# Clearing the scratch tables of a graph kernel with eight wide transfers spread over the first groups of an edge pass

**Profile.** The page is one execution under the profiler, slowest core; times in us unless marked ns, Lnnn a source line. Parts: engine busy times, 40 slices in busy tenths (PEclk is TensorE's granted clock), DMA queues, the critical chain, the costliest instruction groups (busy, mean ns, idle before and its releaser), DMA issues. The chain is left out here.

```text
span 4457.7 us, 82826 instructions
## 1 busy us (share of the span) xinstructions
PE 3615.5 (81%) x18610; PEld 2194.8 (49%) x18610; DVE 2997.1 (67%) x7732; ACT 2100.7 (47%) x7925; POOL 2486.4 (56%) x1919
## 2 busy tenths in 40 slices
PE   4888853499989999999999999866878788388786
PEld 3666641244444444454454454334555555255554
DVE  8666641266656665666666566446888888599998
ACT  4444422254545545555555555225666666333332
POOL 2777760344434434443443443055888888688887
PEclk9999996699999999999999999668999999798988
DMA  2111113212222212221221222027999989500000
GB/s 52 28 28 28 29 40 99 77 48 53 58 51 54 58 48 51 55 55 48 57 57 50 52 59 52 27 58 188 195 197 200 200 192 201 98 15 15 14 0 19
DMA packets 419262, 324.24 MB, mean 73 GB/s; under 512 B 184001, under 2 KB 347468, under 8 KB 418717
## 3 DMA queue, kind: packets, MB, share of 16 engines
q1 hardware_dynamic: 298215, 204.53, 16.5%
q0 software_dynamic: 120752, 116.79, 14.5%
HBM read 215.36 MB, written 105.72 MB: 72 GB/s over the span
## 5 line engine op out<-in xcount | busy, mean ns | idle before, releaser
L1021 POOL DMA_INDIRECT room<-src_rows,room x416 | 404.8, 973 | 1119.8 <-DMA room<-in_order 845.7
L1230 ACT ACTIVATE room<-ps 128x164 f32<-128x164 f32 (+7 forms) x1105 | 430.8, 409 | 879.3 <-PE ps L1440 421.2
L1763 POOL DMA_INDIRECT aggs<-room x416 | 656.4, 1578 | 161.4 <-issue 80.1
L1075 DVE TENSOR_TENSOR room<-ps,room 128x512 f32<-128x512 f32 x520 | 329.0, 682 | 347.1 <-PE ps L1347 346.7
L1021 POOL DMA_INDIRECT room<-dst_rows,room x416 | 461.3, 1109 | 140.6 <-issue 140.6
L540 POOL DMA_INDIRECT in_order<-room x416 | 409.8, 985 | 217.6 <-issue 122.8
L1064 DVE SCALAR_TENSOR_TENSOR room<-ps,room 128x128 f32<-128x128 f32 (+1 forms) x1664 | 455.4, 335 | 109.7 <-PE ps L1364 85.3
L1364 PE MATMUL ps<-room 96*128 96x480 f32 x832 | 384.4, 584 | 1.4 <-DVE room L1064 1.4
L1280 ACT ACTIVATE room<-ps,room 128x32 f32<-128x32 f32 (+1 forms) x1664 | 328.9, 314 | 90.1 <-PE ps L1355 90.1
L2182 ACT ACTIVATE room<-ps 128x500 f32<-128x500 f32 (+1 forms) x350 | 169.9, 499 | 362.9 <-PE ps L2231 308.7
L1876 PE MATMUL ps<-room 128*128 128x352 f32 x832 | 325.3, 474 | 0.0
(11 more groups left out here) (298 smaller groups left out, 7785.2 us busy)
## 6 DMA issues: line engine op xcount, KB each, us to landing
room<-proj_rows SPq DMA_DIRECT2D x416, 272.0 KB
sums<-room SPq DMA_DIRECT2D x416, 82.0 KB
room<-in_order SPq DMA_DIRECT2D x208, 52.0 KB, 2.0
aggs<-room SPq DMA_DIRECT2D x4, 2109.4 KB
room<-aggs SPq DMA_DIRECT2D x20, 390.6 KB
proj_rows<-room SPq DMA_DIRECT2D x1, 7171.9 KB
in_order<-room POOLq DMA_INDIRECT x416, 2.1
room<-src_rows,room POOLq DMA_INDIRECT x416
```

The costliest lines, as they stand in the source:

```text
L1021: nc.gpsimd.indirect_dma_start(to[b][:, t * D:(t + 1) * D], None, table, bass.IndirectOffsetOnAxis(ap=e_pay[q][:, t, c:c + 1].bitcast(I32) ...
L1075: nc.vector.tensor_tensor(by_tile(prod[k]), ps[:, at:at + 2, 256 * half:256 * half + 256].rearrange("p b (i e) -> p b i e", i=2), by_tile( ...
L1230: nc.scalar.activation(out_, in_, ACT.Copy, scale=scale).then_inc(ev.sem, 1)
L1763: nc.gpsimd.indirect_dma_start(aggs[t], bass.IndirectOffsetOnAxis(ap=m_first[k.off % 4][:, t:t + 1], axis=0), m_msg[b][:, t, :], None, com ...
```

**Old kernel.**

| what | value |
|---|---|
| time, median of 3 runs | 4469.06 us (4467.81 to 4479.61) |
| profiled execution: own time, span | 4459.48 us, 4457.7 us |
| busy share of the span: TensorE, VectorE, GpSimd, ScalarE | 81%, 67%, 56%, 47% |
| first edge pass | from about 644 us to about 2800 us |
| clearing transfers | 7171.9 KB x1 (`proj_rows`), 2109.4 KB x4 (`aggs`) |
| granted TensorE clock, slices 7 and 8 of 40 (669 to 892 us) | 0.6 of full speed |
| granted TensorE clock, other slices of the first edge pass | mostly 0.9 |

**Task.**

```python
h = jnp.maximum(_layernorm(x, axis=-1), 0.0)
x = x + _L0_gnn_ref(h, edge_attr_16, edge_attr_4, ..., edge_index)   # softmax over the edges of a node, segment_sum by dst
h = jnp.maximum(_layernorm(x, axis=-1), 0.0)
x = x + _L1_gnn_ref(h, edge_index, edge_attr_4, node_vec1, ...)      # msgs of xj = node_features[col]; segment_sum(msgs, row)
return x
```

**Change tried.** The strip of zeros grows from 160 to 27 x 160 = 4320 floats per partition and is zeroed by one memset of GpSimd as before. The five transfers ahead of the loop go. Instead, SP issues eight transfers inside its loop, one at the end of each odd step among the first sixteen (steps 1, 3, ..., 15): four that each clear one `aggs` table (17,280 contiguous bytes per partition), then four that each clear 6 or 7 of the 27 rows that each partition has in `proj_rows`. Each reads contiguous zeros and writes contiguous rows. The later waits count eight transfers instead of five.

```diff
-        zeros = part(D)[0:P]
+        PARTS = (0, 7, 14, 21, 27)
+        zeros = part(27 * D)[0:P]
...
-                sp.dma_start(proj_rows.rearrange("(p j) (k c) -> p (j k) c", p=P, k=4),
-                             zeros[:, 0:PW // 4].unsqueeze(1).broadcast_to([P, SLOTS // P * 4, PW // 4])
-                             ).then_inc(rest_cleared, 16)
-                for k in range(T):
-                    sp.dma_start(aggs[k].rearrange("(p j) c -> p j c", p=P), zeros.unsqueeze(1).broadcast_to([P, MSG_ROWS // P, D])
-                                 ).then_inc(rest_cleared, 16)
+
+                def clear_rows(j):
+
+                    if not isinstance(j.i, int) or j.off % 2 == 0 or j.off >= 2 * 2 * T:
+                        return
+                    k = j.off // 2
+                    if k < T:
+                        rows = aggs[k].rearrange("(p j) c -> p (j c)", p=P)
+                    else:
+                        at = PARTS[k - T]
+                        rows = proj_rows.rearrange("(p j) c -> p j c", p=P)[:, at:PARTS[k - T + 1], :].rearrange("p j c -> p (j c)")
+                    sp.dma_start(rows, zeros[:, 0:rows.shape[1]]).then_inc(rest_cleared, 16)
 
                 def body(j):
                     n, k = j.ahead(3), j.back(LAG)
@@
                         load(n)
                     if k.exists():
                         store(k)
+                    clear_rows(j)
...
-                sp.wait_ge(rest_cleared, 16 * (1 + T))
+                sp.wait_ge(rest_cleared, 16 * 2 * T)
...
-                pool.wait_ge(rest_cleared, 16 * (1 + T))
+                pool.wait_ge(rest_cleared, 16 * 2 * T)
```

**Effect.** Run time went down by 3.1%.

The kernel with the change takes 4338.34 us (median of 4 runs, 4327.03 to 4344.1); the kernel before took 4474.34 us beside it (median of 4 runs, 4467.81 to 4480.64). The ratio is 0.9693 with a 95% interval of 0.9666 to 0.972: 3.1% faster, some 136 us. The two profiled executions, 4459.48 us before and 4338.38 us after, lie 121 us apart: the runs of the kernel before spread over 13 us, and its profiled one is shorter than all four.

What follows compares the result with a forecast made beforehand. TensorE was taken to bound the first edge pass's steady groups, with a stall right after the start. 4469 - 138 (stall) + 4 (memset) + 4 (held loads, slower gathers) = 4339 us, with 4322 to 4368 us holding it 8 times in 10.

Steps and rivals of the forecast that it cites:

- The main step: First edge pass, near its start: a stall near 138 us, all on the path, which the change removes.
- The size of the stall: VectorE's 154.5 us before five feature additions, less 11.7 ordinary start and about 5 early pace: near 138 us.
- The memset: Ahead of the first gather: the memset grows by 4160 columns, adding 4 us.
- The clears beside the groups: First edge pass: clears of about 15 us, one per two groups, mostly hide; 4 us allowed for held loads and slower gathers.
- The other side: Wide transfers run serially before following loads, eight of 45 us: loss 200 against 130 gained, near 4540 us; slower: 0.03.
- the 145.7 us for which the four last clears held SP: Start of the first edge pass: SP's clearing issues occupy it 145.7 us, so the next groups' payload cannot be loaded.

**Why the prediction was right, and what the terms came to.**

The forecast was 4339 us, and 4338.34 us were measured. That the two agree to within 1 us is luck: the sum starts from 4469 us and takes off 130 us, while the kernel before measured 4474.34 us beside the change, 136 us more, and the two traces lie 121 us apart. The main step holds: the stall after the third group was on the path, and the change removed it. The main cause of the gain is the place of the clears. Before, about 16 MB (15,609 KB) of clears stood in SP's queue ahead of the payload of the fourth group; GpSimd could not gather without it, and everything stood still. With the same narrow rows as before, only moved between the groups, the kernel took 4341.55 us, ratio 0.9719 (0.9692 to 0.9745); with the wide rows ahead of the loop it took 4438.11 us, ratio 0.993 (0.9904 to 0.9957). So the place gives nearly all of the 3.1%, and the width, which makes 26,000 fewer packets, gives nothing more that these intervals can tell once the place is right.

**The size of the stall.** The forecast took 138 us out of the 154.5 us of VectorE's waits. The kernel before waited 138.29 us ahead of its fourth feature addition alone:

```profile
840.30 0.82 DVE L1050 TENSOR_TENSOR room<-room 128x640 f32<-128x640 f32 x1 [138.29 <-DMA room<-dst_rows,room]
```

By the starts of the additions the gap from the third group to the fourth went from 155.2 to 15.2 us, a gain of 140 us. The rest of the 154.5 us was 11.74 us ahead of the first addition and 4.50 us ahead of the second, as the forecast had it.

**The memset.** Forecast 4 us on the path. It grew from 0.23 us to this, with the first gather behind it:

```profile
646.41 3.70 POOL L1010 MEMSET room<- 125x4320 f32 x1
```

The first feature addition came 5.1 us later, 1.6 us of which are the stage before ending later in that execution; 3.5 us remain for the memset.

**The clears beside the groups.** Forecast 4 us, for loads held behind a clear and for slower gathers. The trace shows no such wait: in the first 25 groups VectorE waited for gathers only ahead of the first two additions (11.83 and 0.40 us), before the first clear was issued at 693.70 us. What was lost lies elsewhere. The first three groups lost 3.1 us, also ahead of that clear: between the first and the third addition the same 103 matmuls kept TensorE busy for 25.44 us instead of 21.95 us, at a granted clock shown as 1.00 in both traces, and no run shows why. Groups 4 to 18 lost 8.2 us, of which 7.9 us lie in four intervals between additions in which the granted clock was lower than in the same interval before:

| from addition to addition | before: us, clock | after: us, clock |
|---|---|---|
| 7 to 8 | 15.23, 1.00 | 16.84, 0.90 |
| 8 to 9 | 15.24, 1.00 | 16.80, 0.90 |
| 10 to 11 | 23.21, 0.71 | 24.83, 0.66 |
| 15 to 16 | 17.93, 1.00 | 21.07, 0.84 |

The last of them before and after, then an interval of the kernel with all wide clears ahead of the loop, after those clears had ended (columns as in the windows above):

```profile
1029.69:1047.62 17.93, 17.40 (x85) 9.02 (x84) 11.42 (x33) 10.08 (x32) 8.33 (x8) 1.00 0.25 60
903.03:924.10 21.07, 20.54 (x85) 10.96 (x84) 11.49 (x34) 10.08 (x32) 11.40 (x11) 0.84 0.40 124
...
813.10:829.90 16.80, 15.86 (x70) 8.45 (x68) 9.71 (x27) 8.96 (x29) 11.04 (x11) 0.90 0.26 62
```

The 85 matmuls are the same, and TensorE is busy with them for 20.54 us instead of 17.40 us; in the interval before, it was busy for 17.34 of 17.87 us in both traces. So these microseconds are the clock's. No run shows that the clears bring the clock down: it also falls where no clear runs (the third row), and with narrow rows at the same places groups 4 to 18 took 250 us, against 256.8 us with the wide ones and 248.6 us in the kernel before. From group 18 on, both kernels run at the same pace (1706.6 and 1706.3 us for 86 groups). By the two traces the account is 140 us gained at the stall, less 5.1 us at the first addition, 3.1 us in the first three groups, 8.2 us in groups 4 to 18 and 2.7 us behind the pass: 121 us.

**The other side.** The forecast's way to a loss was clears that each run ahead of the next load, one after another, at a third of the 136 GB/s of the final store, 45 us each. The wide clears, with nothing beside them, ran at 135 GB/s; one of 2.16 MB takes about 16 us at that rate, an estimate, in the 30 us or so that two early groups take, and the loads have three groups of lead. Even narrow rows at the same places, which held SP for 12 to 20 us after a clear of `proj_rows`, stayed within that lead.

**What set the rate of the stall.** With 125 partitions the wide clears ran at 135 GB/s at a DMA share of 0.31 to 0.33; cut over 96 partitions they ran at 324 GB/s at a share of 1.00. The Trainium skill, page DMA: Bandwidth & Descriptors, section Why a DMA increments its semaphore by 16 and not by 1, says that a transfer uses the largest number of engines up to 16 that divides the slowest dimension of both of its sides, which is 5 for 125 and 16 for 96. The two shares agree: 5 of 16 is 0.31. The narrow clears showed 0.36 to 0.39, a little more than that rule gives, and no run here shows why. The faster clears ahead of the loop still gave only a ratio of 0.9781 (0.9751 to 0.9811): the first gathers came late, and VectorE waited 27.03 us and 15.39 us ahead of the first two groups.

**SP's issue time was only a part of it.** The forecast named the 145.7 us for which the four last clears held SP as the cause. In the kernel before, SP and the queue cannot be told apart: the load that the fourth group was waiting for was issued right behind those clears and held SP too, and the first gather came at 828.98 us, when the clears had moved (105 GB/s until 824 us, 25 GB/s from 827 to 828 us):

```profile
803.51 20.17 SPq L947 DMA_DIRECT2D room<-in_order  x1
```

With wide rows ahead of the loop they come apart. There SP had issued that load at 748.27 us, but the gather that needed it began at 786.88 us, 38.6 us later, when the rate of the clears had fallen from 139 to 11 GB/s. And with narrow rows between the groups SP was held for 12 to 20 us at a time, and no group waited. So a load waits for what is queued ahead of it, even when the engine that issues it is done. By the Trainium skill, page DMA: Bandwidth & Descriptors, section Queues, rings and completion order, each DMA engine takes the descriptors of a ring in order; that delay of 38.6 us agrees.

**What to carry to other kernels.**

Bulk transfers without a reader nearby cost little where they are cut into pieces and put between the loads of a loop with lead, one piece for as much time as it takes to move; the same bytes at the front of the queue stop the loop from the end of its lead until they have moved. Look in the timeline for the first load issued after a bulk transfer and for the first instruction that uses it: the time from the end of the issue to that use is the queue, and an issue that has ended does not mean that the data is there. Widening the rows of such a block (ratio 0.993 here), or using more DMA engines for it (0.9781), makes it shorter, but a part of the wait moves to the next user of those engines. Whether clears issued by another engine than SP would leave the loads alone was not tried.

**What the runs showed of the hardware.**

Transfers of 125 partitions used a third of the DMA engines' time: share 0.33 and 135 GB/s, against 1.00 and 324 GB/s for 96 partitions. Rows of 544 to 640 bytes instead of 13 to 17 KB cost a quarter to a third of the rate: 89 to 105 GB/s in the windows of the kernel before, against 132 to 137 GB/s. A transfer of few rows can hold its issuing engine as well: the four wide clears of `proj_rows`, behind four others, held SP for 55.24 us, and the load behind them for 30.49 us. And a lower granted clock lengthens a group as a wait would: 21.07 us at 0.84 against 17.93 us at 1.00, with the same 85 matmuls.
